# Loads of x in batches of four with a reordered layer norm, and a token mix on VectorE alone

## What was changed

The loads of x are named in batches of four instead of two. The second step of the layer norm of tile j-1 (bias and normalisation) is put in program order ahead of the first step of tile j (statistics) rather than behind it. The subtractions of the receptance mix all run on VectorE.

```diff
@@ first layer norm
           (lambda j=j, xr_=xr_: lambda g: g.dma_start(xr_[:, :], x_t[128 * j:128 * (j + 1), :]))(),
-          writes=[f"xring{j % 4}"], is_dma=True, name=f"ldx{j}", batch=f"x{j // 2}")
+          writes=[f"xring{j % 4}"], is_dma=True, name=f"ldx{j}", batch=f"x{j // 4}")
...
+        if len(pend_s2) > 0:
+            a, sb_ = pend_s2.pop(0)
+            ln_stage2(*a, sbase=sb_)
         ln_stage1(*args, sbase=8 * (j % 4))
         pend_s2.append((args, 8 * (j % 4)))
-        if len(pend_s2) > 1:
-            a, sb_ = pend_s2.pop(0)
-            ln_stage2(*a, sbase=sb_)
@@ mix
-    def mix(dst_of, dst_tok_of, mub, mu_tok, tag, extra_reads=(), dscrs=None, tchs=(3, 2, 1, 0),
-            d_offload=False):
+    def mix(dst_of, dst_tok_of, mub, mu_tok, tag, extra_reads=(), dscrs=None, tchs=(3, 2, 1, 0)):
...
-                d_eng = "sp" if (d_offload and cb % 2 == 0) else "dve"
-                A(d_eng, (lambda o0=o0, wd=wd, ds=ds: lambda v: v.tensor_sub(
+                A("dve", (lambda o0=o0, wd=wd, ds=ds: lambda v: v.tensor_sub(
...
-        tchs=(3, 2), d_offload=True)
+        tchs=(3, 2))
...
-        tchs=(1, 0), d_offload=True)
+        tchs=(1, 0))
```

## The computation

```python
x = x + attention(layernorm(x))      # q, k with rope, causal softmax, Wo, bo
h = layernorm(x)
h_prev = shift_by_one_token(h)       # zeros ahead of the first
xr = mu_r * h + (1 - mu_r) * h_prev
xk = mu_k * h + (1 - mu_k) * h_prev
r = sigmoid(xr @ W_r)
x = x + r * (square(relu(xk @ W_k)) @ W_v)
```

## The kernel as it stood

| | |
|---|---|
| time, median | 974.34 us |
| the profiled execution | 973.22 us, span of its slowest core 971.7 us |
| TensorE / VectorE / ScalarE / GpSimd busy | 757.3 / 584.0 / 437.4 / 59.6 us |
| TensorE busy in 0 to 25, 25 to 50, 50 to 75, 75 to 100 us | 2.91, 4.17, 5.06, 16.84 us |
| DMA share in the same four stretches | 0.88, 0.96, 0.58, 0.12 |
| TensorE busy in 740 to 765 us | 7.83 us |

### Profiler output for the unedited kernel

How to read it: one execution, slowest core, us unless ns; L and a number is a source line. 1 busy time by engine, 2 the same in 40 slices (tenths; PEclk the granted TensorE clock), 3 DMA queues, 4 the chain that set the end, 5 groups by cost and what they waited for, 6 DMA issues and landing times.

```text
span 971.7 us, 12997 instructions; the slowest of 8 cores (959.2 to 971.7 us)
## 1 busy us (share of the span) xinstructions
PE 757.3 (78%) x4288; PEld 299.9 (31%) x4288; DVE 584.0 (60%) x724; ACT 437.4 (45%) x580; POOL 59.6 (6%) x99
## 2 busy tenths in 40 slices
PE   0216999969998878787878787859997599297998
PEld 0113444423332222222222222212433244043443
DVE  4454453562645757575757575755777887056587
ACT  3444331311337676767677776742444133022200
POOL 3100010000000000001300000000002320101000
PEclk9999999989999898989898999987999699598999
DMA  8960337320000000002840000010002300500633
GB/s 193 190 161 25 84 67 140 87 54 1 4 4 3 9 4 9 3 9 33 203 171 9 4 9 4 9 49 1 1 1 27 61 1 1 86 1 6 125 152 152
DMA packets 21121, 52.30 MB, mean 54 GB/s; under 512 B 3360, under 2 KB 5408, under 8 KB 21056
## 3 DMA queue, kind: packets, MB, share of 16 engines
q0 software_dynamic: 10816, 24.20, 13.6%
q1 hardware_dynamic: 8704, 23.07, 7.6%
q10 hardware_dynamic: 1536, 4.20, 1.9%
HBM read 47.26 MB, written 8.39 MB: 57 GB/s over the span
## 4 chain that ended last, share of the span: by engine, by line
PE 55%; DVE 15%; ACT 13%; DMA 9%; issue 5%; POOL 1%; DVEq 0%; ACTq 0%; SPq 0%; POOLq 0%
ACT er L491 11%; PE psO L505 11%; DVE denl L523 5%; DMA xri<-x 5%; PE psO L402 5%; PE psA L474 5%; PE psA L402 3%; PE psO L768 3%; PE psA L352 3%; PE psB L598 3%; PE psB L402 3%; DVE xr L671 2%; PE psB L352 2%; PE psA L598 2%; DVE stats L282 2%
## 5 line engine op out<-in xcount | busy, mean ns | idle before, releaser
L523 DVE RECIPROCAL denl<-psO 64x1024 f32<-64x1024 f32 x32 | 209.9, 6560 | 120.7 <-PE psO L513 120.5
L505 PE MATMUL psO<-er,vsb 128*64 128x512 bf16 (+3 forms) x640 | 182.8, 366 | 73.1 <-ACT er L491 47.7
L491 ACT ACTIVATE er<-psA 128x1024 bf16<-128x1024 f32 (+1 forms) x160 | 150.3, 940 | 129.3 <-PE psA L479 88.8
L513 PE MATMUL psO<-er,ones 128*64 128x512 bf16 (+3 forms) x640 | 188.5, 376 | 0.0
L491 ACT ACTIVATE er<-psB 128x1024 bf16<-128x1024 f32 (+2 forms) x160 | 136.4, 852 | 13.4 <-PE psB L488 8.2
L505 PEld LDWEIGHTS psO<-er,vsb 128*64 128x64 bf16 x640 | 47.9, 109 | 143.8 <-issue 137.2
L320 PE MATMUL psO<-idb,hs 128*128 128x128 bf16 x128 | 16.2, 306 | 71.0 <-ACT hs L305 68.6
L474 PE MATMUL psA<-qt,kt 64*128 64x512 bf16 (+1 forms) x160 | 61.3, 383 | 0.0
L479 PE MATMUL psA<-qt,kt 64*128 64x512 bf16 (+1 forms) x160 | 61.3, 383 | 0.0
L418 DVE TENSOR_TENSOR swp<-swp,sinb 128x2048 bf16<-128x2048 bf16 x16 | 19.6, 1225 | 66.3 <-DMA swp<-qraw 56.8
L479 PE MATMUL psB<-qt,kt 64*128 64x512 bf16 (+2 forms) x160 | 56.5, 353 | 0.3
(11 more groups left out here) (130 smaller groups left out, 1213.3 us busy)
## 6 DMA issues: line engine op xcount, KB each, us to landing
xri<-x SPq DMA_DIRECT2D x16, 512.0 KB, 6.2
ax<-x POOLq DMA_DIRECT2D x16, 512.0 KB, 13.3
out<-ax SPq DMA_DIRECT2D x16, 512.0 KB, 2.6
swp<-qraw ACTq DMA_DIRECT2D x24, 128.0 KB, 2.4
swp<-qraw SPq DMA_DIRECT2D x24, 128.0 KB, 2.6
wa<-wq POOLq DMA_DIRECT2D x8, 256.0 KB, 12.5
wb<-wk POOLq DMA_DIRECT2D x8, 256.0 KB, 13.8
wa<-wv POOLq DMA_DIRECT2D x8, 256.0 KB, 11.1
```

What stands on the lines that cost most here:

```text
L491: A("act", (lambda sreg=sreg, es=es, w=w: lambda sc: sc.activation(es[:, :].rearrange("p (a b) -> p a b", a=2)[:, :, 0:w], sreg[:, :].rear ...
L505: lambda t: t.matmul(psO[0:64, ocol + rel:ocol + rel + w], E_v[:, 1024 * J + 64 * h:1024 * J + 64 * h + 64], es[:, ecol:ecol + w], start=( ...
L513: lambda t: t.matmul(psO[64:128, ocol + rel:ocol + rel + w], ones128[:, 0:64], es[:, ecol:ecol + w], start=(J == 0), stop=(J == nJ - 1), t ...
L523: A("dve", (lambda psO=psO: lambda v: v.reciprocal(DENl[64:128, :], psO[64:128, :]))(), reads=[otokA, otokB], writes=["denl"], name=f"rcp{ ...
```

## On the chip

New time over old: 1.013, so slower.

The changed kernel takes 985.15 us (median of 17 runs) against 974.29 us (median of 18 runs of the kernel before, taken with them). The ratio is 1.013, 95% interval 1.0097 to 1.0164: slower, by a little over 1%. The medians are over all runs, the ratio over the runs outside the second, slower state of the chip, which is why the two differ a little.

What follows compares the result with a forecast made beforehand. The first stage was taken to be bound by a loop in which statistics precede the normalisation that frees a buffer for the next load. Sum: 974.3 + 16.5 (first stage) - 2 (mix) = 989 us, range 981 to 998.

Steps and rivals of the forecast that it cites:

- Loading takes turns with computing: First stage, layer norm of x: each batch's last load waits for the previous batch's fourth normalisation; 23.4 us per batch, 16.5 lost.
- the last load of every batch: First stage: load that follows the fourth normalisation of the batch before, put at 5.5 us in each batch's 23.4.
- The longer step: First stage, tile to tile: two PSUM copies before the bias, then normalisation, square and small operations; 4.3 us instead of 3.5.
- The mix on VectorE: Second stage, first receptance matmul's wait: eight slices on VectorE alone take 9.6 us instead of 10.9; with 0.7 more, 2 back.
- a small VectorE operation ahead of it: Second stage, before the first mix: an operation stretched by GpSimd's first subtraction is freed, 0.7 us.
- all later mixes hide behind matmuls: Second stage, mixes after the first: hidden behind matmuls, so no term in the sum.
- The strongest way to the other side: First stage: four loads in flight fill the DMA engines, pair gaps vanish, stage ends some 4 us earlier; 969 us in all.

## Looking back

### Why the prediction was right

The main cause of the slowdown is that four buffers hold exactly one batch of four loads. No tile of a batch can be read before its last load has landed, and that load must wait until the fourth tile of the batch before has been normalised. So the last load of each batch and the computing take turns, and the projections, which wait for the whole stage, start at 102.5 us instead of 86.8 (mean of the cores). Two changes that free a batch from waiting for the one just before it each give the loss back: with eight buffers, all else as in the changed kernel, the time is 968.0 us, 17 us less, and only the first batch is waited for; with loads in pairs, four buffers then holding two batches, it is 968.5 us.

The direction and the mechanism were forecast: 989 us were predicted, against 974.3 before; 985.15 was measured, inside the range of 981 to 998.

- **Loading takes turns with computing.** Forecast for the first stage, the loads of x with their layer norm: the batches land at about 14, 37, 61 and 84 us, the last normalisation ends near 102. Profiled core: first sums at 15.1, 39.1, 62.7 and 84.5, end at 102.2. The stage was forecast to grow by 16.5 us; it grew by 16.2 on this core and by 15.7 on the mean of the eight. One term of it came out well partly by luck: 5.5 us were put down for the last load of every batch, from a single wait in the kernel before, and the waits from the fourth normalisation to the next sum were 6.6, 5.9 and 3.7 us on the profiled core.
- **The longer step.** Forecast 4.3 us per tile instead of 3.5, from two PSUM copies between the reciprocal and the bias and a chain of normalisation, square and small operations; measured 4.26. The chain without the copies already took 3.80, so the copies are about 0.46 of the 0.76 us. But the step is no independent cost. With the old order put back inside each batch the step fell to 3.5 and only 3.7 us of the time returned (981.49 us): each batch was 1.6 us shorter, and on the profiled core's second batch the next landing slipped from 5.9 to 7.2 us behind the fourth normalisation. With loads in pairs the new order cost nothing (968.53 us against 971.04 with the old one).
- **The mix on VectorE.** Forecast 2 us back: 1.3 by a shorter first wait of the receptance matmuls and 0.7 by a small VectorE operation ahead of it that GpSimd no longer stretches. With the mix changed alone the kernel took 971.04 us against 973.59, by the ratio 2.8 us less (0.9971, interval 0.9959 to 0.9983). On core 1 the first wait fell from 11.55 to 10.52 us and the wait of the transposes ahead of it, in which the small operation lies, from 5.3 to 4.6. The part left out of the sum is a second wait for the mix, for a later chunk, which fell from 1.45 to 0.50 us. The statement that all later mixes hide behind matmuls was not quite so.
- **What was too high.** 989 is 4 us above the median. The stage was put 0.8 us too long against the mean of the cores and the gain of the mix about 0.8 us too small. With both put right the sum is 974.3 + 15.7 - 2.8 = 987.2. What is left is not clear of the noise: 989 against 974.3 is a ratio of 1.015, and the measured one lies between 1.0097 and 1.0164.
- **The strongest way to the other side** was that four loads in flight would keep the DMA engines fuller and end at 969. With four buffers the last load of a batch could not start before the batch before was normalised. The time of that case came about where a batch no longer waited for the one before: with batches of four in eight buffers (968.0 us), and just as well with pairs in four (968.5). In the changed kernel the DMA share in the first 50 us fell from 0.88 and 0.96 to 0.73 and 0.91.

### What to carry to other kernels

Give a batch that must land as a whole buffers for two batches; with as many buffers as loads in a batch, the tail of the transfer stood between every two batches here. A smaller batch is the other way to get there: pairs in four buffers were as fast as fours in eight. Before you price a change of order on a chain, ask what else sets its pace: here a step 0.76 us longer per tile cost nothing with loads in pairs, where the loads set the pace, and undoing it in the batches of four returned 3.7 us of the 9.6 that the shorter step had promised (2.4 per batch). A small engine-side gain in another stage (2.8 us here) can hide part of such a loss, so time the halves of a mixed change apart.

### What the runs showed of the hardware

A VectorE operation was stretched by a subtraction on GpSimd beside it. Kernel before, timeline of the first mix and one row of a later one:

```profile
755.63 1.04 POOL L667 TENSOR_TENSOR dscrd<-h2t 128x512 bf16<-128x512 bf16 x1 [4.67 <-DVE xr L671]
755.88 1.34 DVE L671 SCALAR_TENSOR_TENSOR xr<-dscrd,murb,h2t 128x512 bf16<-128x512 bf16 x1
...
798.40 1.29 DVE L667 TENSOR_TENSOR dscrd<-h2t 128x511 bf16<-128x511 bf16 x1
```

The multiply-add takes 0.75 us with no GpSimd work beside it, and in the changed kernel all of them take 750 to 754 ns. Of the sixteen subtractions on GpSimd, twelve stood beside a multiply-add stretched to about 1.35 us and three beside a subtraction stretched from 0.42 to 1.29; ahead of the first one a product of 128x1 took 0.85 us instead of 0.16. So every subtraction given to GpSimd spared VectorE 0.42 us of work and cost it 0.6 to 0.9. The Trainium skill, "SBUF — State Buffer", section "Who interferes with whom", says that a VectorE instruction with two SBUF inputs contends with a GpSimd instruction that reads SBUF; the trace agrees, 1.34 against 0.75 us.

The length of one 512 KB load went with the traffic of its stretch (seen together, not tested apart): in the changed kernel the last load of a batch took 6.36 us in the stretch with a DMA share of 0.91, 5.70 in that with 0.60 and 3.50 in that with 0.14.
